# GRU sweeps: the even chunks' reset and update gates share one PSUM bank, seeded by one ScalarE copy, and GpSimd adds the input part of their candidate

**Profile.** How to read it: one execution, slowest core, us unless ns; L and a number is a source line. 1 busy time by engine, 2 the same in 40 slices (tenths; PEclk the granted TensorE clock), 3 DMA queues, 4 the chain that set the end, 5 groups by cost and what they waited for, 6 DMA issues and landing times.

```text
span 228.6 us, 4979 instructions; the slowest of 8 cores (227.4 to 228.6 us)
## 1 busy us (share of the span) xinstructions
PE 219.2 (96%) x1656; PEld 179.4 (79%) x1656; DVE 174.9 (77%) x389; ACT 162.7 (71%) x479; POOL 113.5 (50%) x164
## 2 busy tenths in 40 slices
PE   8699999999999999999999999889999999999992
PEld 3132688888888888888888888768888888888781
DVE  3054794158776899999999876678888888888886
ACT  2105346266857887877876787987899988989983
POOL 2000002122224355445444379797788878788972
PEclk9999999999999999999999999999999999999999
DMA  6999980000000000000000000000000000000013
GB/s 125 265 310 330 330 298 6 0 3 0 1 0 0 3 0 3 3 4 0 0 3 0 3 0 3 3 0 3 0 1 4 0 3 0 6 0 0 3 46 138
DMA packets 3084, 10.84 MB, mean 47 GB/s; under 512 B 738, under 2 KB 738, under 8 KB 2804
## 3 DMA queue, kind: packets, MB, share of 16 engines
q1 hardware_dynamic: 2592, 10.49, 14.3%
q10 hardware_dynamic: 468, 0.05, 0.2%
HBM read 9.49 MB, written 1.05 MB: 46 GB/s over the span
## 4 chain that ended last, share of the span: by engine, by line
PE 76%; POOL 4%; ACT 3%; DVE 2%; issue 2%; ACTq 0%; POOLq 0%; DVEq 0%
PE p_rn L897 25%; PE p_z L897 12%; PE p_rn L865 12%; PE p_z L865 6%; PE p_rn L855 3%; PE p_rn L857 3%; PE p_rn L884 3%; PE p_rn L886 3%; PE p_rn L877 2%; PE p_z L877 2%; PE p_z L855 1%; PE p_z L857 1%; POOL d L341 1%; POOL add L331 1%; POOL wih_sb L323 1%
## 5 line engine op out<-in xcount | busy, mean ns | idle before, releaser
L331 POOL TENSOR_TENSOR add<-wo_sb,x_sb 128x256 f32<-128x256 f32 x88 | 64.4, 734 | 53.8 <-ACT x_sb L467 40.2
L897 PE MATMUL p_rn<-d,whh 128*128 128x256 f16 x320 | 55.1, 273 | 1.0 <-POOL d L341 0.6
L897 PE MATMUL p_rn<-h,whh 128*128 128x256 f16 x256 | 43.9, 273 | 0.0
L897 PE MATMUL p_z<-d,whh 128*128 128x256 f16 x160 | 43.6, 272 | 0.0
L432 ACT ACTIVATE wk_sb<-p_rn 128x256 f32<-128x256 f32 x76 | 29.1, 383 | 14.3 <-PE p_rn L897 12.1
L467 ACT ACTIVATE x_sb<-p_rn 128x256 f32<-128x256 f32 x88 | 33.6, 382 | 4.3 <-DVE p_rn L662 2.3
L897 PEld LDWEIGHTS p_rn<-d,whh 128*128 128x128 f16 x320 | 30.8, 98 | 6.0 <-POOL d L341 2.0
L662 DVE TENSOR_TENSOR p_rn<-p_rn,gi 128x256 f32<-128x256 f32 x80 | 34.0, 425 | 1.8
L897 PE MATMUL p_z<-h,whh 128*128 128x256 f16 x128 | 34.9, 272 | 0.0
L689 DVE TENSOR_TENSOR_SCAN h_cur<-p_z,h_cur,add 128x256 f32<-128x256 f32 x40 | 29.6, 747 | 5.3 <-POOL add L331 5.2
L689 DVE TENSOR_TENSOR_SCAN h<-p_z,h,add 128x256 f16<-128x256 f32 x40 | 29.8, 746 | 3.4 <-POOL add L331 3.3
(11 more groups left out here) (167 smaller groups left out, 382.2 us busy)
## 6 DMA issues: line engine op xcount, KB each, us to landing
wih_sb<-w_ih SPq DMA_DIRECT2D x4, 768.0 KB, 16.9
whh_sb<-w_hh SPq DMA_DIRECT2D x4, 768.0 KB, 23.0
x_sb<-x SPq DMA_DIRECT2D x4, 256.0 KB, 4.6
wk_sb<-wkT SPq DMA_DIRECT2D x1, 1024.0 KB, 10.0
wo_sb<-woT SPq DMA_DIRECT2D x1, 1024.0 KB, 14.0
out<-xb SPq DMA_DIRECT2D x4, 256.0 KB, 2.1
q_b<-q ACTq DMA_DIRECT2D x1, 16.0 KB
rw_b<-rms_w ACTq DMA_DIRECT2D x1, 16.0 KB
```

Of the source, the lines that this page charges most:

```text
L331: pool.tensor_tensor(add[:, i % SLOTS, :], zc[:, i % SLOTS, :], nt[:, i % SLOTS, :], ALU.mult).then_inc(add_ready, 1)
L897: last = pe.matmul(places[g], whh16[:, h, columns(g)], states_of(i, h)[:, h, s], start=False, stop=(n == C - 1), skip_group_check=True)
```

**Old kernel.**

| | us |
|---|---|
| time, median of 3 runs | 230.09 (230.04 to 230.49) |
| the profiled execution's own time | 230.63 |
| its span on the slowest core | 228.6 (all cores 227.4 to 228.6) |
| TensorE busy | 219.2 |
| VectorE busy | 174.9 |
| ScalarE busy | 162.7 |
| GpSimd busy | 113.5 |

**Reference program.**

```python
x = x + L0(x)      # block sums, keys, softmax over 8 blocks, projection, layer norm
def cell(h, x):    # L1: a GRU over T = 512 steps, D = 512
    gi = x @ W_ih + b_ih
    gh = h @ W_hh + b_hh
    i_r, i_z, i_n = jnp.split(gi, 3, axis=-1)
    h_r, h_z, h_n = jnp.split(gh, 3, axis=-1)
    r = jax.nn.sigmoid(i_r + h_r)
    z = jax.nn.sigmoid(i_z + h_z)
    n = jnp.tanh(i_n + r * h_n)
    h_new = (1.0 - z) * n + z * h
x = x + L1(cond_2048, x)
```

**Change tried.** An even item of a coarse, fine or final sweep keeps its reset products beside its update products in one bank, and only its candidate products in the other. One ScalarE copy of 512 columns seeds both gates, in place of two identity matmuls in a coarse sweep, and of two identity matmuls and a copy of 256 columns in a fine one. In the coarse sweeps the even items' candidate products are no longer added to in the bank: VectorE writes the gated product to SBUF, GpSimd adds the input part. The first and the middle sweep have one more matmul in each even item after the first. The five update banks are divided, three for even items and two for odd ones. The lags in the lists of ScalarE, VectorE and GpSimd change; of them the diff below keeps the line of the seeds.

```diff
@@ -118,6 +118,8 @@
+        base_rz = wih_sb[:, :, 0:2 * T].rearrange("p c (s k t) -> p c s k t", s=2, k=2)
+        base_n16 = wih_sb[:, :, 2 * T:3 * T].bitcast(F16).rearrange("p c (m t) -> p m c t", m=2)
@@ -159,15 +161,23 @@
+
+        def z_bank(i):
+            return p_z[i // 2 % 3 * 2 if i % 2 == 0 else i // 2 % 2 * 2 + 1]
+
+        def z_bank_free(i):
+
+            return i - (6 if i % 2 == 0 else 4) + 1
+
...
@@ -228,14 +238,46 @@
+        def paired(i):
+
+            return chunk(i) % 2 == 0
+
+        def beside(i):
+
+            return kind(i) in (COARSE, FINE, FINAL) and paired(i)
+
+        def seeds(i):
+
+            return sum(kind(j) in (FINE, FINAL) or beside(j) for j in range(i + 1))
+
+        def summed_apart(i):
+
+            return kind(i) == COARSE and paired(i)
+
+        def count_apart(i):
+
+            return sum(summed_apart(j) for j in range(i + 1))
+
+        def kept_z(i):
+            return base_rz[:, chunk(i), ORDER[i % ITEMS][0], 1, :] if paired(i) else base_z[:, chunk(i), seg(i)]
+
+        def kept_r(i):
+            return base_rz[:, chunk(i), ORDER[i % ITEMS][0], 0, :] if paired(i) else grz[:, i % SLOTS, GATE_R, :]
+
+        def kept_halves(i):
+
+            if paired(i):
+                return [base_n16[:, m, chunk(i), seg(i)] for m in range(2)]
+            return [t[:, chunk(i), :, seg(i)] for t in (base_high, base_low)]
+
         def products_r(i):
-            return p_rn[i % RN_BANKS][:, 0:L]
+            return z_bank(i)[:, 0:L] if beside(i) else p_rn[i % RN_BANKS][:, 0:L]
 
         def products_n(i):
             return p_rn[i % RN_BANKS][:, L:2 * L]
 
         def update(i):
-            return p_z[i % Z_BANKS][:, 0:L]
+            return z_bank(i)[:, L:2 * L] if beside(i) else z_bank(i)[:, 0:L]
@@ -310,18 +352,27 @@
 
+                def argument(i):
+
+                    if summed_apart(i):
+                        pool.wait_ge(rhn_ready, i - ITEMS + 1)
+                        if i >= ITEMS + SLOTS:
+                            pool.wait_ge(n_ready, i - SLOTS + 1)
+                        pool.tensor_tensor(npre[:, i % SLOTS, :], rhn[:, i % SLOTS, :],
+                                           gi[:, chunk(i), GATE_N, seg(i)], ALU.add).then_inc(npre_summed, 1)
+
...
@@ -428,14 +480,17 @@
-                        act.wait_ge(rn_done, i + 1)
+                        if beside(i):
+                            act.wait_ge(z_done, i + 1)
+                        else:
+                            act.wait_ge(rn_done, i + 1)
                         act.activation(rs[:, i % SLOTS, :], products_r(i), ACT.Sigmoid).then_inc(r_ready, 1)
 
                 def update_gate(i):
@@ -447,31 +502,45 @@
                 def seed(i):
 
+                    if kind(i) == COARSE and beside(i):
+                        act.wait_ge(h_ready, z_bank_free(i))
+                        if SWEEPS[i // ITEMS - 1] == INPUT:
+                            act.wait_ge(grz_ready, i - ITEMS + 1)
+                        act.copy(z_bank(i)[:].rearrange("p (k t) -> p k t", k=2),
+                                 gi[:, chunk(i), 0:GATE_N, seg(i)]).then_inc(seeded, 1)
                     if kind(i) in (FINE, FINAL):
-                        act.wait_ge(h_ready, i - Z_BANKS + 1)
+                        act.wait_ge(h_ready, z_bank_free(i))
                         if SWEEPS[i // ITEMS - 1] == MID:
                             act.wait_ge(grz_ready, i + 1 - (N_COARSE + 1) * ITEMS)
                             if late(i - ITEMS):
                                 act.wait_ge(bases_kept, late_count(i - ITEMS))
-                        act.copy(update(i), base_z[:, chunk(i), seg(i)]).then_inc(seeded, 1)
+                        if beside(i):
+                            act.copy(z_bank(i)[:].rearrange("p (k t) -> p k t", k=2),
+                                     base_rz[:, chunk(i), ORDER[i % ITEMS][0]]).then_inc(seeded, 1)
+                        else:
+                            act.copy(update(i), kept_z(i)).then_inc(seeded, 1)
 
                 def tanh(i):
-                    act.wait_ge(npre_ready, i + 1)
+                    if summed_apart(i):
+                        act.wait_ge(npre_summed, count_apart(i))
+                    else:
+                        act.wait_ge(npre_ready, i + 1 - count_apart(i))
                     if i >= SLOTS:
                         act.wait_ge(add_ready, i - SLOTS + 1)
-                    act.activation(nt[:, i % SLOTS, :], products_n(i), ACT.Tanh).then_inc(n_ready, 1)
+                    argument = npre[:, i % SLOTS, :] if summed_apart(i) else products_n(i)
+                    act.activation(nt[:, i % SLOTS, :], argument, ACT.Tanh).then_inc(n_ready, 1)
 
...
@@ -506,14 +575,14 @@
...
-                                     (0, 0, -0.35, -0.75, (-0.05, -0.4), (-0.35, -1.55), (-0.75, -2.25), (-0.7, -0.6)),
...
+                                     (0, (-1.6, -1.7), -0.35, -0.75, (0.2, -0.3), (-0.6, -1), (-0.75, -1.1), (-1.5, -0.35)),
...
@@ -650,14 +719,17 @@
                         dve.scalar_tensor_tensor(out=products_n(i), in0=r, scalar=b_n, in1=gi[:, c, GATE_N, s],
                                                  op0=ALU.mult, op1=ALU.add).then_inc(npre_ready, 1)
                     elif kind(i) in (COARSE, MID):
-                        dve.scalar_tensor_tensor(out=products_n(i), in0=products_n(i), scalar=b_n, in1=r,
+                        if summed_apart(i) and i >= ITEMS + SLOTS:
+                            dve.wait_ge(npre_summed, count_apart(i - SLOTS))
+                        gated = rhn[:, i % SLOTS, :] if summed_apart(i) else products_n(i)
+                        dve.scalar_tensor_tensor(out=gated, in0=products_n(i), scalar=b_n, in1=r,
                                                  op0=ALU.add, op1=ALU.mult).then_inc(rhn_ready, 1)
                     else:
                         dve.tensor_tensor(products_n(i), products_n(i), r, ALU.mult).then_inc(rhn_ready, 1)
 
                 def argument(i):
 
-                    if kind(i) != INPUT:
+                    if kind(i) != INPUT and not summed_apart(i):
                         dve.wait_ge(rhn_ready, i - ITEMS + 1)
                         dve.tensor_tensor(products_n(i), products_n(i), gi[:, chunk(i), GATE_N, seg(i)],
                                           ALU.add).then_inc(npre_ready, 1)
...
@@ -835,9 +907,9 @@
 
                         j = i - RN_BANKS
                         pe.wait_ge(n_ready, j + 1)
-                    if i >= Z_BANKS and kind(i) not in (FINE, FINAL):
-
-                        pe.wait_ge(h_ready, i - Z_BANKS + 1)
+                    if i >= Z_BANKS and (kind(i) in (INPUT, MID) or kind(i) == COARSE and not beside(i)):
+
+                        pe.wait_ge(h_ready, z_bank_free(i))
                     if kind(i) in (INPUT, MID):
                         if kind(i) == INPUT and first:
                             pe.wait_ge(x1T_ready, s.stop // P)
@@ -859,12 +931,18 @@
                                                      skip_group_check=True)
                                     if g in ends and n == C - 1:
                                         last.then_inc(ends[g], 1)
+                                if n == 0 and m >= 2 and paired(i):
+                                    pe.matmul(z_bank(i)[:, L:2 * L], whh16[:, h, columns(GATE_R)],
+                                              at_mid[:, h, s], start=False, stop=True, skip_group_check=True)
                             return
                         for g in (GATE_R, GATE_N, GATE_Z):
                             for h in range(C):
                                 last = pe.matmul(places[g], wih_sb[:, h, columns(g)], x1T[:, h, s],
                                                  start=(h == 0 and g != GATE_N), stop=(h == C - 1),
                                                  skip_group_check=True)
+                                if m >= 2 and paired(i) and g == GATE_Z and h == 0:
+                                    pe.matmul(z_bank(i)[:, L:2 * L], blank[:, 0:P], blank[:], start=False, stop=True,
+                                              skip_group_check=True)
                             if g in ends:
                                 last.then_inc(ends[g], 1)
                         return
@@ -872,20 +950,26 @@
                         if k == 1 and first:
                             pe.wait_ge(whh16_ready, C)
                             pe.wait_ge(ident16_made, 1)
-                            pe.wait_ge(gi16_ready, 6 if m == 0 else ITEMS)
-                        for g in (GATE_R, GATE_Z):
+                        if k == 1 and not beside(i):
+                            pe.wait_ge(gi16_ready, m // 2 + 1)
+                        for g in (GATE_R, GATE_Z) if not beside(i) else ():
                             pe.matmul(places[g], ident16[:], gi16[c][:, g, s], start=True, stop=False,
                                       skip_group_check=True)
                     else:
```

(72 more changed lines are left out.)

**Forecast.** The prediction took TensorE to bound the kernel where the change acts: 230.1 us, less 7.1 for 66 fewer matmuls, plus 2.6 of waits in the coarse and fine sweeps, gives 225.6 us, range 223.0 to 228.2.

**After the run.** The edit saved 1.6% of the run time.

| | us |
|---|---|
| before, median of 4 runs | 230.09 (230.04 to 230.49) |
| after, median of 4 runs | 226.82 (226.25 to 227.0) |
| ratio, 95% interval | 0.9836 (0.9808 to 0.9864) |
| the profiled execution after, its own time | 226.25 |
| its span on the slowest core | 224.8 (all cores 224.1 to 224.8) |

The kernel is 3.27 us faster. First the lines of the page after that answer to those shown of before: the busy shares in 40 slices, and the chain that ended last. TensorE has only 46% of the chain instead of 76%; VectorE, ScalarE and "issue" have come into it.

The account below looks back on a forecast made before the run.

Parts of the forecast that it names:

- 7.1 us from 66 matmuls fewer: On TensorE: 72 identity matmuls removed from even items, six matmuls added; net 66 at 0.107 us, all on the path.
- 2.6 given back: Waits set against the matmul gain: about 1 us for ScalarE in the coarse sweeps, 1.6 us in the fine ones.
- TensorE bounds the kernel, 0.107 us a matmul: Coarse and fine stretches: TensorE always busy, so an item costs 1.50 us in coarse sweeps, 1.71 us in fine ones.
- VectorE would not be in the way: Coarse sweeps: VectorE loses 16 additions of 0.425 us, 0.21 us per item on the mean, against TensorE's 0.107.
- ScalarE, nearly full, holds the coarse sweeps back by about 1 us: Two coarse items need 2.8 us on ScalarE and 2.8 on TensorE, so about 1 us of the gain is lost.
- Waits in the fine sweeps, 1.6 us, from the chain and the odd banks: Gates-to-difference chain keeps its length while fine items shrink, and odd update gates rotate through two banks: 1.6 us of waits.

**Why the range held, and why the sum was 1.2 us too low.**

The forecast was 225.6 us: 7.1 us from 66 matmuls fewer, less 2.6 given back. Measured were 226.82 us, 3.27 less than before: by the stages, 7.2 us, less 4.8 lost in the coarse, fine and final sweeps, plus about 0.8 that stood in no term.

- **TensorE bounds the kernel, 0.107 us a matmul.** Right where it stays the slowest, with a price a little too low: 112 in a window of 12 us counts matmuls that began ahead of it, and from start to start they were 0.1095 us apart, so 66 are worth 7.2 us and not 7.1. The third and the fourth fine sweep together went from 28.02 to 26.44 us on TensorE, 1.58 of the 1.75 that sixteen matmuls are worth.
- **VectorE would not be in the way.** Right: in a coarse stretch of 12 us its busy time fell from 11.73 to 10.56 us. With the coarse sweeps put back as before the change, and the fine ones kept, it was 11.73 again, and the coarse stage took 1.0 us more (228.6 us in all, beside 230.86 for the kernel before).
- **ScalarE, nearly full, holds the coarse sweeps back by about 1 us.** This is the step that failed, in size and in mechanism. The coarse sweeps gave 1.0 of 3.5 us; 2.5 were lost. The forecast compared sums of work, engine by engine, and found 2.8 against 2.8 us for two items. What holds them at 3.01 is the order: the 0.52 us of the wide seed (the copy of 512 columns) stand in ScalarE's queue ahead of a reset gate and a tanh, on which GpSimd's next addend, VectorE's scan and, 0.14 us too late, TensorE depend; and behind that addend come GpSimd's candidate sum, its tanh and the next wide seed, so that the round closes in 3.01 us without TensorE. With the seed at half its width the coarse stage was 0.86 us shorter. With GpSimd's candidate sum at half its width a steady coarse sweep was 0.15 us shorter, and the stage no shorter. With the seed moved behind that tanh nothing was gained, as TensorE then waited up to 0.3 us per pair for the other tanh, that frees a candidate bank. And with the seed narrow and a further gate taken off ScalarE, which left it 20% idle, nothing more was gained. So it isn't ScalarE's capacity but rounds that close through its fixed order, GpSimd's sum and three candidate banks.
- **Waits in the fine sweeps, 1.6 us, from the chain and the odd banks.** The size was 0.7 us too small, 2.3 us measured; the place was wrong. The third and fourth fine sweep lost only 0.2 us together. The first two lost 1.3: they took 30.87 us before and 30.44 after, where sixteen matmuls are worth 1.75. The first has its own order in the queues, with a round of 3.65 us for two items; it took 14.8 us from last scan to last scan before and after, as matmuls do not shorten that round. In the order of the later sweeps it took 13.96 us, but the join to the middle sweep got longer, so that 0.5 us were left for the stage, and no gain shows on the whole time. The final sweep lost the other 0.8: it took 14.53 us on TensorE before and 14.48 after, and the weight loads waited 1.6 us in it for GpSimd's differences, where it was 0.7 before. No run changed that. The two banks of the odd items were hardly in the way: ahead of their 20 narrow seeds ScalarE stood idle for 0.4 us in all, where it was 1.0 ahead of all 40 seeds before.
- **Not in the sum:** the end, from the first output transpose on, 9.81 to 9.39 us, which pays back half of what the final sweep lost. Its cause was not tried; the new kernel's lags and output banks differ there. This was luck for the forecast, as was the low cost of the six added matmuls: 4.8 us of waits alone, set against 7.2, would have given 227.7 us, still in the range (up to 228.2), but 2.1 above the forecast.

The main cause of the outcome: 66 matmuls left the engine that sets the pace, worth 7.2 us, and more than half of that went into waits, in the coarse sweeps and the first fine one in rounds through in-order queues that were already about as long as TensorE's items. 2.5 us were lost in the coarse sweeps (the wide seed on ScalarE and the sum on GpSimd, and behind them the banks) and 2.3 in the fine and final ones (1.3 in the first two, 0.8 in the final one), together 4.8. Against them stand 0.4 won at the end and 0.4 by which the six added matmuls cost less, in the stages measured, than the 0.7 set down for them; that leaves 4.0 of the 7.2, and so the 3.27 us of gain, to rounding. Of the fine part, 0.5 us was shown by a run to come from the first sweep's order; the rest is placed by the traces and not explained by a run. What holds the coarse sweeps at 2.95 us for two items once the seed is narrow is read from the trace as a wait for a bank, and was not tested.

**What to carry to other kernels.**

When an engine at its limit loses work, do not only add up the work of the others: follow the rounds, from a freed buffer or a new state through every in-order queue back to it, and compare their length with the new period. A long operation that takes over work costs twice, its own time and the delay of all that stands behind it, and moving it may only hand the delay to the next round. Judge each stage by itself, since one stage's order may have been its limit all along.

**What the runs showed of the hardware.**

- A saturated-looking TensorE can hide gaps: 12.00 of 12 us busy with 112 matmuls and with 106, as each is shown with 273 ns while they start 109.5 ns apart in the one case and 116 in the mean in the other. The weight loads (10.69 and 9.47 us) show the gap. A count in a window, divided into its length, gives too low a price, 107 ns here: the distance of two starts that are a known number of matmuls apart gives the right one (12.27 us for 112).
- On ScalarE, operations of 256 columns shown with 0.37 to 0.39 us start 0.26 to 0.28 us apart when nothing is waited for, and after one of 512 columns (0.58 us) the next starts 0.52 us later: the added 256 columns cost 0.25 us of the queue. Behind a tanh that reads SBUF, shown with 0.42 us, the next starts 0.32 us later.
